# Splitting the first table's transfer and moving the third table's transfer to SyncE's ring

### Which function is being tuned?

```python
h = gelu(embedding @ W0 + b0)
h = gelu(h @ W1 + b1)
att = softmax((h @ W2 + b2) / T)
agg_w = einsum('bk,koi->boi', att, weight[..., 0])
agg_b = att @ bias_k
out = einsum('boi,bih->boh', agg_w, x) + agg_b[:, :, None]
...
x = x + L0_attn(L0_cond(x, cond_128))
x = x + L0_ffn(L0_cond2(x, cond_128, fside_S_0))
x = x + L1_attn(L1_cond(x, cond_128))
x = x + L1_ffn(L1_cond2(x, cond_128))
```

### What was edited?

The first table goes in two transfers: columns up to the start of `w1` (398 of 830 columns: embedding, `w0`, `b01`), then the rest, with a semaphore of its own, for which TensorE waits ahead of the second layer and VectorE ahead of the logits' bias. The third table is issued by SyncE after x, fc1T and expert and ahead of the first weights, instead of by ScalarE after the second table.

```diff
+P1_FIRST = P1["w1"].start
...
-DMA_SIGNALS = """p1_in p2_in p3_in p4_in x_in latent_in bits_in z_stored"""
+DMA_SIGNALS = """p1_in p1_rest_in p2_in p3_in p4_in x_in latent_in bits_in z_stored"""
...
-        sp.dma_start(p1, t["pack1"]).then_inc(S["p1_in"], 16)
+        sp.dma_start(p1[:, 0:P1_FIRST], t["pack1"][:, 0:P1_FIRST]).then_inc(S["p1_in"], 16)
+        sp.dma_start(p1[:, P1_FIRST:], t["pack1"][:, P1_FIRST:]).then_inc(S["p1_rest_in"], 16)
         sp.dma_start(x[:, :, :], t["x"].rearrange("(i p) n -> p i n", p=P)).then_inc(S["x_in"], 16)
         sp.dma_start(fc1T[:, :, :], t["fc1T"].rearrange("(k p) n -> p k n", p=P)).then_inc(S["latent_in"], 16)
         sp.dma_start(expert, t["expert"].rearrange("(k p) n -> p k n", p=P)).then_inc(S["latent_in"], 16)
+        sp.dma_start(p3[:, :], t["pack3"]).then_inc(S["p3_in"], 16)
         for k in range(BUFFERS):
             load(k)
...
         act.dma_start(p2, t["pack2"]).then_inc(S["p2_in"], 16)
-        act.dma_start(p3[:, :], t["pack3"]).then_inc(S["p3_in"], 16)
...
-        dve.wait_ge(S["p1_in"], 16)
+        dve.wait_ge(S["p1_rest_in"], 16)
         dve.wait_ge(S["logits"], 1)
...
             if layer:
+                pe.wait_ge(S["p1_rest_in"], 16)
                 pe.wait_ge(S["gelu"], 1)
```

### What does the profiler show before the change?

How to read it: one execution, slowest core, us unless ns; L and a number is a source line. 1 busy time by engine, 2 the same in 40 slices (tenths; PEclk the granted TensorE clock), 3 DMA queues, 4 the chain that set the end, 5 groups by cost and what they waited for, 6 DMA issues and landing times.

```text
span 162.2 us, 2191 instructions; the slowest of 8 cores (159.4 to 162.2 us)
## 1 busy us (share of the span) xinstructions
PE 133.7 (82%) x801; PEld 103.4 (64%) x801; DVE 87.0 (54%) x196; ACT 66.9 (41%) x139; POOL 62.8 (39%) x69
## 2 busy tenths in 40 slices
PE   0074899999999999969899463859699999999991
PEld 0063758868568757857678242448387779998780
DVE  0002120765819414988965889969947354920431
ACT  3025104445864769902692242463671242303010
POOL 4000300916599891041089536538000059640200
PEclk9999999999999999999999999599999999999999
DMA  4999999720245865000007433224100002000011
GB/s 99 262 293 294 348 315 328 253 105 18 112 137 173 219 154 185 0 2 0 0 8 204 131 113 102 68 81 174 77 4 0 0 2 69 0 0 0 0 65 65
DMA packets 6266, 18.09 MB, mean 111 GB/s; under 512 B 496, under 2 KB 752, under 8 KB 6128
## 3 DMA queue, kind: packets, MB, share of 16 engines
q1 hardware_dynamic: 5968, 15.69, 30.8%
q10 hardware_dynamic: 288, 2.27, 5.0%
HBM read 17.43 MB, written 0.52 MB: 111 GB/s over the span
## 4 chain that ended last, share of the span: by engine, by line
PE 73%; DVE 12%; ACT 5%; DMA 4%; issue 4%; DVEq 0%; ACTq 0%
PE psum L167 12%; PE psum L166 11%; PE psum L165 11%; DMA ternary<-in_pack 4%; PE psum L1015 3%; PE psum L937 3%; PE psum L928 3%; PE psum L1086 2%; PE psum L913 2%; PE psum L909 2%; PE psum L864 2%; DVE arena L777 1%; DVE psum L609 1%; PE psum L1129 1%; PE psum L949 1%
## 5 line engine op out<-in xcount | busy, mean ns | idle before, releaser
L356 POOL TENSOR_TENSOR w_low<-stage,w_high 128x512 fp32r<-128x512 f32 (+2 forms) x42 | 49.3, 1199 | 30.2 <-ACT w_high L396 30.2
L396 ACT ACTIVATE w_high<-stage 128x512 fp32r<-128x512 f32 (+2 forms) x42 | 23.1, 593 | 5.7 <-DMA stage<-in_g 3.1
L165 PE MATMUL psum<-w_high,h_split 128*128 128x448 f32 (+2 forms) x56 | 21.6, 385 | 0.0
L167 PE MATMUL psum<-w_high,h_split 128*128 128x448 f32 (+2 forms) x56 | 20.3, 363 | 0.0
L166 PE MATMUL psum<-w_low,h_split 128*128 128x448 f32 (+2 forms) x56 | 20.3, 362 | 0.0
L396 ACT ACTIVATE arena<-psum 128x512 f32<-128x512 f32 (+3 forms) x22 | 11.2, 516 | 21.6 <-PE psum L898 5.6
L390 POOL TENSOR_TENSOR arena<-arena,choice 128x448 f32<-128x448 f32 x4 | 3.7, 934 | 28.6 <-DVE choice L823 18.9
L165 PE MATMUL psum<-w_high,inner_split 128*128 128x512 f32 x30 | 11.9, 396 | 0.0
L167 PE MATMUL psum<-w_high,inner_split 128*128 128x512 f32 x30 | 11.8, 393 | 0.0
L166 PE MATMUL psum<-w_low,inner_split 128*128 128x512 f32 x30 | 11.8, 392 | 0.0
L165 PEld LDWEIGHTS psum<-w_high,h_split 128*128 128x128 f32 x56 | 10.6, 189 | 1.8 <-issue 0.7
(11 more groups left out here) (203 smaller groups left out, 283.5 us busy)
## 6 DMA issues: line engine op xcount, KB each, us to landing
bit_stage<-in_bits SPq DMA_DIRECT2D x1, 2560.0 KB, 26.0
stage<-in_up SPq DMA_DIRECT2D x4, 512.0 KB, 17.0
stage<-in_down SPq DMA_DIRECT2D x4, 512.0 KB, 3.6
stage<-in_g SPq DMA_DIRECT2D x4, 448.0 KB, 3.6
stage<-in_u SPq DMA_DIRECT2D x4, 448.0 KB, 3.5
tables<-in_pack ACTq DMA_DIRECT2D x1, 1718.0 KB, 14.9
stage<-in_d SPq DMA_DIRECT2D x3, 512.0 KB, 3.4
tables<-in_pack SPq DMA_DIRECT2D x1, 566.0 KB, 25.6
```

The source lines that it names most:

```text
L165: pe.matmul(out, lhs[0], rhs[0], start=start, stop=False)
L167: return pe.matmul(out, lhs[1], rhs[0], start=False, stop=stop)
L356: g.tensor_tensor(low, src, f32(high), ALU.subtract).then_inc(w_low, 1)
L396: copy = lambda dst, src, **k: a.activation(dst, src, ACT.Copy, **k)
```

### How long did it take before?

| | |
|---|---|
| measured, median of 3 runs | 164.38 us (164.21 to 164.52) |
| profiled execution, span of the slowest core (core 0) | 162.2 us |
| spans of the 8 cores | 159.4 to 162.2 us |
| TensorE matmul busy | 133.7 us (82%) |
| first table, 415 KB: issued by SyncE | 0.74 us |
| x, fc1T, expert: 512, 512, 256 KB, issued by SyncE | 1.18, 1.65, 2.16 us |
| second table, 498.5 KB: issued by ScalarE | 0.73 us |
| third table, 1718 KB: issued by ScalarE | 1.16 us |
| TensorE's first matmul; first matmul of its loop | 8.08 us; 17.32 us |

### What was predicted before the run?

TensorE bounds the loop from 17.32 us: 133.7 us busy in a span of 162.2. Of 2.2 us won ahead of it, the third table's landing leaves 0.6; most reaches the end: 164.4 - 0.5 = 163.9 us, range 162.7 to 165.2.

### Did it help?

The edit cost 1.4% of the run time.

The change made the kernel slower: 166.7 us median against 164.3 us, ratio 1.0143 (95% interval 1.0101 to 1.0185), or about 2.35 us (1.7 to 3.0). One of its four runs, 178.27 us, came while two cores had a granted clock of 0.87 and 0.85, and is left out of the ratio, though not out of the 166.7; the other three took 165.73, 166.28 and 167.16 us.

What follows compares the result with a forecast made beforehand.

Steps and rivals of the forecast that it cites:

- the new gate is the table, at about 16.7 us: Ahead of TensorE's loop: third table lands last of 4.0 MB, near 16.7 us by summed rates, leaving 0.6 us gain.
- The wait now ends about 1.2 us before the chain: Kernel before, ahead of the loop: third table lands about 16.1 us; small matmuls, Gelu, softmax and pairing end at 17.3.
- First part of the first table near 5.5 us: Start of the kernel: the first transfer, 199 of 415 KB, lands near 5.5 us, so the first layer begins earlier.
- the chain of small networks 2.2 us sooner: Ahead of the loop: small matmuls, Gelu, softmax and pairing end near 15.1 us instead of 17.3, 2.2 us won.
- The rest of the first table near 8 us: Ahead of the second layer: the remainder lands near 8 us, so layer 1 starts near 8.1 instead of 10.27.
- one gain and one cost: Ahead of the loop: split wins 2.2 us; the third table's later landing, about 16.7 us, leaves 0.6 of it.
- The way to the other side: Early transfers: one ring moves less than two, table lands near 18.2 us, loop starts 0.9 us late: 165.3 us.
- The loop carries a shift of its start to the end: TensorE's main loop: a chain of TensorE work, so most of the 0.6 us should reach the end.
- The first matmuls of the loop: Loop start, a smaller risk: these matmuls, 1.89 us for eight, stay slow longer after a longer pause; no size given.

### Why was the prediction wrong?

The prediction was 163.9 us, faster by 0.5 us, with a range of 162.7 to 165.2; the kernel took 166.7 us, 1.0143 of the time before.

**The main cause.** TensorE waits for the third table before its loop, and the change put that table last of 4.0 MB of early transfers. On the profiled core it landed at 18.93 us instead of about 16.1; the loop began at 19.17 us instead of 17.32 and never made it up, 144.7 us to the end against 144.9. With the third table moved and the first table left whole, the kernel took 1.0082 of the time before, and with the whole change but TensorE's wait for the table moved from ahead of the loop to the table's first read it took 0.9924. The second of these isolates the cause: same transfers, no wait ahead of the loop, no loss.

**The step that failed: "the new gate is the table, at about 16.7 us".** The gate was named rightly, its time was not. The prediction summed the rates and took the moment at which 4.0 MB had been moved for the moment of landing. The sum itself held: by the 4-us stretches the changed kernel had moved 4.0 MB at about 16.6 us. But the table landed at 18.93, 2.3 us later, when about 4.8 MB had been moved. The lag is mostly a tail: the 16 DMA engines that carried the table reported their shares done between 16.03 and 18.93 us (the 16 increments of its semaphore), half of them by 17.18, and the wait ends only with the last. When nothing was issued behind the table, the tail was still there: the last two microseconds before the landing moved only 165 and 28 GB/s. The transfers behind it add little: without them the table landed 14.3 instead of 14.8 us after its issue, averaged over the cores of one execution each. The kernel before had shown this lag already: there expert, the last to land of the six early transfers, came 16.7 us after its issue at 2.16, at 18.9 us, also some 2.2 us after the 4.0 MB mark. That one row would have given a time within 0.1 us for whichever transfer is last of the six; averaged over the cores it is 18.0 us for expert before and 18.1 for the table in the changed kernel.

**"The wait now ends about 1.2 us before the chain."** This took the third table, at about 16.1 us, for the last thing that the wait asks for. x landed later, at 16.4 us on the profiled core, and on core 4 it ended the wait, at 16.7. The slip did no harm, as in the changed kernel x landed at 10.6 us.

**First part of the first table near 5.5 us, the chain of small networks 2.2 us sooner.** Too much for the profiled core. There the part landed at 7.0 us, for half the bytes, against 8.0 before; the chain ended 1.0 us sooner, not 2.2. The other cores had it at 4.7 to 6.3 us. The miss did no harm, as the third table was later than either.

**The rest of the first table near 8 us.** Right, at 7.9 us, but only because the move keeps the third table off the other ring. With the first table split and the third table left on ScalarE's ring, the rest landed at 11.7 us on average, against 7.5 in the changed kernel, and the kernel took 1.0126 of the time before: from 6 to 9 us each ring moved 54 packets, but the third table's ring 0.74 MB and this one 0.08 MB. The prediction saw the two parts of the change as one gain and one cost. Each alone costs, and they do not add: the move takes away the split's harm and brings its own.

**The way to the other side.** The prediction named a late table as the strongest risk and gave 165.3 us for it, with a poorer rate of a single ring as the reason. The rate was not poorer (247, 298, 317 GB/s in three stretches against 259, 307, 281), and putting the table right behind x, on the same ring, brought it back by 2.0 us on average. So the outcome came by the risk's path, but through place and tail, and was larger.

**What held.** The loop carries a shift of its start to the end: 1.85 us of start made 1.7 us of span. The first matmuls of the loop took 1.89 us for eight, as before, in spite of the longer pause.

### What carries over to other kernels?

When a transfer gates an engine, take its landing from a row in which some transfer is last of the same bytes, not from the moment at which the bytes add up; here the difference was 2.2 to 2.3 us. Before moving a large transfer back, look at where the wait for it stands: this table is first read 6 to 8 us after it lands, and moving the wait to that read turned a loss of 1.4% into a gain of 0.8%. Two rings do not share bytes evenly: a small urgent transfer beside a large one with long rows landed 4 us later here (11.7 us against 7.5), and it was early again when the large one came behind it on the same ring. Starting the large one later on its own ring was not tried.

### What did the runs show of the hardware?

- Two rings at once did not move more than one: 259, 307, 281 GB/s in three stretches with ScalarE's and SyncE's ring active, 247, 298, 317 with SyncE's alone from about 7.3 us on. But the shares of bytes were far from even. From 6 to 9 us, on the slowest core of the kernel with the first table split and the third table on ScalarE's ring, each ring moved 54 packets, 0.74 MB in rows of 13.7 KB on one and 0.08 MB in rows of 1.7 KB on the other. The Trainium skill, page "DMA: Bandwidth & Descriptors", section "Queues, rings and completion order", says that each engine takes whole packets in turn from the rings with work; the equal counts agree. No run changed the row length alone.
- A transfer lands in pieces: the 16 increments of the third table's semaphore came over 2.9 us on the profiled core of the changed kernel, and over 2.8 us on average of its cores. With nothing issued behind the table it was 2.3 us on average.
- In each pair of neighbouring cores one got its first table late. Before, it was there for TensorE at 8.1, 8.0, 7.5 and 7.9 us on cores 0, 2, 4, 6 and at 6.2, 6.1, 6.1 and 6.3 us on cores 1, 3, 5, 7. In the changed kernel the late ones of the pairs were cores 0, 2, 5 and 6. These runs don't show why. In the profiled execution of before the slowest core was a late one (162.2 us), and the early ones, whose loops started near 15.4 us and so nearly 2 us sooner, took at most 160.3 us.
